# Row tile 0's exponentials first, masks in that order, and two matmuls of zeros in place of five, in a Macaron layer's attention stage

## The chip, the cores and the metric

The program runs on the 8 cores of one Trainium2 chip, each core on its own share of the tokens, with no traffic between cores. The metric is the device time in microseconds (us) of the slowest core. Engines: TensorE (PE in rows, PEld its weight loads), VectorE (DVE), ScalarE (ACT), GpSimd (POOL) and SyncE (SP), which each work through their own list of instructions in order and wait for each other by semaphores.

## The reference

A layer of three blocks on x of 2 x 1024 tokens of 128 features: half a mixture of experts, an attention without projections, and half a mixture of experts again. The part that matters here is the attention:

```
x = x + 0.5 * ffn(layernorm(x))                  # 4 experts, top 2, exact gelu
n = layernorm(x)
probs = softmax(n @ n.T / sqrt(128))             # 1024 keys of the own sequence
small = probs < 0.01
casimir = (sum of probs where small) @ W.T       # the sum broadcast over features
sparse = where(small, 0, probs) / (its row sum + 1e-9)
x = x + sparse @ n + casimir * 0.01
x = x + 0.5 * ffn(layernorm(x))
```

## The kernel before

A core computes the first mixture for all 1024 tokens of its sequence (units 0 to 31), and then the attention and the second mixture for its own 256 tokens alone, which are two row tiles of 128: q = 0 and q = 1. Everything in the attention stage is cut by q. The 1024 keys come in three parts c: part 0 has 512 keys, part 1 has 256, and END (c = 2) has the last 256, whose normalised rows are ready last.

The stage, for each part: `normed_T(c)` transposes the normalised rows on TensorE (L559), `aT_copy(c)` copies them out of PSUM on ScalarE (L688, aT), `scores(c, q)` multiplies (L569), and `exp(c, q)` on ScalarE (L773, expS) takes the exponential and its row sum, the latter in an ACTIVATION_READ_ACCUMULATOR of its own. Then VectorE: `early_sum(q)` adds the sums of parts 0 and 1 (L1140, Z_early), `threshold(q)` adds END's and multiplies by 0.01 (L1146, Z_thresh), and `keep(q, i)` zeroes what lies below the threshold, piece by piece (L1153, kept). Tile 0 has three pieces, of 256, 256 and 512 keys, tile 1 has two of 512. `full_sum(q)` is a sum and a reciprocal (L1160, L1162), `kept_sums(q)` five tiny operations, `attention_vacuum(q)` adds the casimir part to X (L1181), and `attention_out(q)` adds the attention's result to X (L1188).

Each kept piece is transposed by TensorE (`kept_T(q, i)`, L576), copied by ScalarE (`keptT_copy(q, i)`, L688, keptT) and multiplied (`attend(q, i)`, L586). Then each tile is normalised again, transposed (`x_T`, L500), copied (`first_own_copy`, L936 for tile 0), and the second mixture runs to the end, on TensorE almost without a break, from the first `own_ups` (L427) at 73.36 us.

The order of the work is written out by hand in each engine's list. `SCORE_ORDER` gives the order of the scores on TensorE: (0,0), (0,1), (1,0), (END,0), (1,1), (END,1). `EXP_ORDER` gives the count of exponentials that a waiting instruction asks for, and agrees with the order of the calls on ScalarE. `keep_warm(n)` (L593) issues n matmuls of zeros, 256 columns each, into a bank that nobody reads: `WARM_FOR_MASK` of them between the last scores and the first `kept_T`, `WARM_FOR_COPY` of them ahead of the first `attend`.

Of the kernel before, what the change touches and what calls it, by code (L numbers as in the profile page):

```python
# [20 lines left out]
OT = 2  # L21
# [13 lines left out]
def build(nc, data, out):  # L35
# [36 lines left out]
    NPART = len(PARTS)  # L72
    END = NPART - 1
# [13 lines left out]
    PIECES = [[(0, N // 4), (N // 4, N // 2), (N // 2, N)], [(0, N // 2), (N // 2, N)]]  # L87
# [5 lines left out]
    ADDS_OF_FIRST = 4  # L93


    WARM_FOR_MASK, WARM_FOR_COPY = 5, 2

    OWN_EARLY = 3
    OWN_AHEAD = 2
# [26 lines left out]
    with ExitStack() as ctx:  # L126
# [120 lines left out]
        def keys(c):  # L247

            return slice(PARTS[c][0] * P, (PARTS[c][0] + PARTS[c][1]) * P)
# [65 lines left out]
        def scores_at(c, q):  # L315

            bank = (y_ps[:, 0, :], prep_ps[:])[q] if c == END else h_ps[:, OT * q + c, :]
            return bank[:, 0:PARTS[c][1] * P]

        SCORE_ORDER = [(0, q) for q in range(OT)] + [(c, q) for q in range(OT) for c in range(1, NPART)]  # L320
        EXP_ORDER = [(0, 0), (0, 1), (1, 0), (END, 0), (1, 1), (END, 1)]

        def scored(c, q):

            return SCORE_ORDER.index((c, q)) + 1

        def exp_count(c, q):

            return EXP_ORDER.index((c, q)) + 1

        def piece_count(q, i):

            return len(PIECES[0]) * q + i + 1

        def piece_ps(q, i):
            u = piece_count(q, i) - 1
            first, end = PIECES[q][i]
            return (h_ps[:, u, :] if u < NBUF else y_ps[:, 1, :])[:, 0:end - first]
# [47 lines left out]
        def _(pe):  # L386
# [29 lines left out]
            def own_ups(t):  # L416

                pe.wait_ge(own_xT_done, t + 1)
                if t == 0:
                    pe.wait_ge(keptT_done, ALL_PIECES)  # L420
                for u in range(FFN1_UNITS, FFN1_UNITS + OWN_EARLY):
                    _, e, ks, _, n, _ = UNITS[u]
                    if t > 0:
                        pe.wait_ge(own_gelu, t * (u - FFN1_UNITS + 1))
                    for i, k in enumerate(ks):
                        cols = slice((k % HT) * P, (k % HT + 1) * P)
                        last = mm(h_ps[:, u % NBUF, i * n + t * P:i * n + (t + 1) * P], w1_raw(e)[:, cols],  # L427
                                  own_xT[:, t * P:(t + 1) * P], start=True, stop=True)
                    last.then_inc(own_up if t < OT - 1 else h_up, 1)
# [13 lines left out]
            def rows_down(u, tiles):  # L443

                _, _, ks, _, n, share = UNITS[u]
                for t in tiles:
                    for i, k in enumerate(ks):
                        last = mm(rows_ps(share, t), h_full[:, u % NBUF, i * n + t * P:i * n + (t + 1) * P], w2_raw[:, k, :],  # L448
                                  start=(k % HT == 0 and (t == 0 or share in (LAST_ROW_SHARE, LAST_SHARE))),
                                  stop=(k % HT == HT - 1 and (t == n // P - 1 or share in (LAST_ROW_SHARE, LAST_SHARE))))  # L450
                    if u == len(UNITS) - 1 and t < OT - 1:
                        last.then_inc(own_rows_ps, 1)
                    if u == END_UNITS[-1] and t < OT - 1:
                        last.then_inc(end_rows_ps, 1)
                if OT - 1 in tiles:
                    last.then_inc(h_used, 1)
# [229 lines left out]
        def _(act):  # L686
            def copy(dst, src):
                return nc.scalar.activation(dst, src, ACT.Copy)  # L688
# [5 lines left out]
            def load_gelu_table():  # L694

                act.wait_ge(ones_done, 1)
                nc.scalar.activation(table_warm[:], ones[:, 0:1], ACT.Gelu)
# [69 lines left out]
            def aT_copy(c):  # L767
                act.wait_ge(aT_ps, c + 1)
                copy(aT[:, keys(c)], aT_ps_of(c)).then_inc(aT_done, 1)

            def exp(c, q):
                act.wait_ge(score_ps, scored(c, q))
                nc.scalar.activation(expS[:, q, keys(c)], scores_at(c, q), ACT.Exp, scale=SCALE,  # L773
                                     accum_out=Z_part[:, q, c:c + 1]).then_inc(exp_done, 1)

            def keptT_copy(q, i):
                act.wait_ge(keptT_ps, piece_count(q, i))
                first, end = PIECES[q][i]
                copy(keptT[:, q, first:end], piece_ps(q, i)).then_inc(keptT_done, 1)
# [43 lines left out]
            normalise_part1()  # L823
            exp(0, 0)
            aT_copy(1)
            exp(0, 1)
            aT_copy(END)
            exp(1, 0)
            exp(END, 0)
            exp(1, 1)  # L830
            exp(END, 1)
            for q in range(OT):
                for i in range(len(PIECES[q])):
                    keptT_copy(q, i)
            load_gelu_table()
            for u in range(OWN_AHEAD):
                early_gelu(FFN1_UNITS + u, 0)
# [76 lines left out]
        def _(dve):  # L914
# [222 lines left out]
            def early_sum(q):  # L1137

                dve.wait_ge(exp_done, exp_count(END - 1, q))
                ve.tensor_tensor(Z_early[:, q:q + 1], Z_part[:, q, 0:1], Z_part[:, q, 1:2],  # L1140
                                 ALU.add).then_inc(z_early_done, 1)

            def threshold(q):
                dve.wait_ge(z_early_done, q + 1)
                dve.wait_ge(exp_done, exp_count(END, q))
                ve.tensor_scalar(Z_thresh[:, q:q + 1], Z_part[:, q, END:END + 1], Z_early[:, q:q + 1], THRESH, ALU.add,  # L1146
                                 ALU.mult).then_inc(thresh_done, 1)

            def keep(q, i):
                if i == 0:  # L1150
                    dve.wait_ge(thresh_done, q + 1)
                first, end = PIECES[q][i]
                ve.scalar_tensor_tensor(out=kept[:, q, first:end], in0=expS[:, q, first:end], scalar=Z_thresh[:, q:q + 1],  # L1153
                                        in1=expS[:, q, first:end], op0=ALU.is_ge, op1=ALU.mult,
                                        accum_out=kept_part[:, q, i:i + 1]).then_inc(kept_done, 1)

            def full_sum(q):

                one = slice(q, q + 1)
                ve.tensor_tensor(Z[:, one], Z_part[:, q, END:END + 1], Z_early[:, one], ALU.add).then_inc(att_small[q], 1)  # L1160
                dve.wait_ge(att_small[q], 1)
                ve.reciprocal(inv_Z[:, one], Z[:, one]).then_inc(att_small[q], 1)  # L1162

            def kept_sums(q):

                one = slice(q, q + 1)
                dve.wait_ge(kept_done, piece_count(q, len(PIECES[q]) - 1))
                ve.tensor_reduce(kept_sum[:, one], kept_part[:, q, 0:len(PIECES[q])], AX.X, ALU.add).then_inc(att_small[q], 1)
                dve.wait_ge(att_small[q], 3)
                ve.tensor_tensor(vac[:, one], Z[:, one], kept_sum[:, one], ALU.subtract).then_inc(att_small[q], 1)  # L1170
                ve.scalar_tensor_tensor(out=den[:, one], in0=Z[:, one], scalar=SUM_EPS, in1=kept_sum[:, one],
                                        op0=ALU.mult, op1=ALU.add).then_inc(att_small[q], 1)
                dve.wait_ge(att_small[q], 4)
                ve.tensor_tensor(vac_share[:, one], vac[:, one], inv_Z[:, one], ALU.mult).then_inc(att_small[q], 1)
                dve.wait_ge(att_small[q], 5)
                ve.reciprocal(inv_den[:, one], den[:, one]).then_inc(att_small[q], 1)

            def attention_vacuum(q):
                dve.wait_ge(w_sum_done, 1)
                dve.wait_ge(att_small[q], 6)  # L1180
                ve.scalar_tensor_tensor(out=X[:, q, :], in0=w_sum_all[:], scalar=vac_share[:, q:q + 1], in1=X[:, q, :],  # L1181
                                        op0=ALU.mult, op1=ALU.add).then_inc(att_vac, 1)
# [46 lines left out]
            for u in range(FFN1_UNITS):  # L1229
# [23 lines left out]
                if u in (18, 19, 21, 22):  # L1253
                    i = (18, 19, 21, 22).index(u)
# [45 lines left out]
            keep(0, 1)  # L1300
            early_sum(1)
            keep(0, 2)
            threshold(1)
            full_sum(0)
            keep(1, 0)
            kept_sums(0)
            attention_vacuum(0)
            keep(1, 1)
            full_sum(1)
            attention_out(0)  # L1310
            own_norm_start(0)
# [64 lines left out]
```

## Time and profile before

| | us |
|---|---|
| median of 3 runs | 91.12 (91.01 to 91.2) |
| the profiled execution's own time | 92.05 |
| its span on the slowest core, 5 | 90.3 |
| spans of the eight cores | 88.5 to 90.3 |
| PE / DVE / ACT / POOL busy in that span | 84.5 / 65.9 / 58.8 / 20.6 |
| granted TensorE clock | 1.000 on six cores, 0.998 on cores 0 and 6 |

The span is from the first to the last instruction of core 5 in one profiled execution; 1.75 us of that execution's time lie around it. Times in the sections below are us from the start of core 5's span. The attention stage is the stretch from about 60 to 73 us.

### The profile page before, as it was taken

What the parts mean: (1) busy time and instruction counts of PE and PEld (TensorE: products, weight loads), DVE (VectorE), ACT (ScalarE), POOL (GpSimd) and SP (SyncE); (2) the same over time, 40 slices, a digit from 0 to 9 for tenths busy, and PEclk for the clock granted to TensorE, in tenths of its full rate; (3) what the DMA queues carried; (4) which work ended last, traced back from release to release, by engine and by line L of the source; (5) the groups of instructions that cost most, each with busy time, mean ns of one, the idle gap of its engine ahead of it and who ended that gap; (6) DMA issues with size and microseconds to landing.
All of it is one profiled execution on the core that took longest, in us unless ns stands there. A gap on an engine that the chain in (4) does not pass through costs nothing.

```text
span 90.3 us, 1511 instructions; the slowest of 8 cores (88.5 to 90.3 us)
## 1 busy us (share of the span) xinstructions
PE 84.5 (94%) x498; PEld 71.8 (80%) x498; DVE 65.9 (73%) x225; ACT 58.8 (65%) x127; POOL 20.6 (23%) x33
## 2 busy tenths in 40 slices
PE   3999769999999999999999999999999999999990
PEld 3769568866878887877888899995679979999980
DVE  2375057979999898799998978998289871894241
ACT  0733299886979769696868664846875557839210
POOL 5060054280000068583241002207000201000000
PEclk9999999999999999999999999999999999999999
DMA  0979670004720004720000000000000000000001
GB/s 10 269 182 239 193 267 37 0 1 61 305 116 4 0 0 65 305 102 0 0 0 7 0 0 0 0 0 0 0 0 11 0 0 0 0 7 0 0 0 58
DMA packets 2719, 5.05 MB, mean 56 GB/s; under 512 B 536, under 2 KB 1432, under 8 KB 2456
## 3 DMA queue, kind: packets, MB, share of 16 engines
q1 hardware_dynamic: 2136, 4.56, 17.6%
q10 hardware_dynamic: 576, 0.41, 1.5%
q8 instruction: 4, 0.07, 0.3%
q14 instruction: 3, 0.02, 0.1%
HBM read 4.80 MB, written 0.16 MB: 55 GB/s over the span
## 4 chain that ended last, share of the span: by engine, by line
PE 74%; DMA 11%; DVE 7%; ACT 3%; SPq 1%; issue 1%
DMA w_raw<-data 11%; PE h_ps L413 9%; PE h_ps L407 8%; PE h_ps L410 8%; PE y_ps L448 8%; PE y_ps L487 7%; PE y_ps L489 6%; PE y_ps L488 6%; PE y_ps L484 4%; PE h_ps L427 3%; PE y_ps L586 2%; PE h_ps L576 2%; PE prep_ps L586 2%; DVE X L1108 2%; ACT expS L773 1%; DVE aN L930 1%
## 5 line engine op out<-in xcount | busy, mean ns | idle before, releaser
L1046 DVE TENSOR_TENSOR h_lo<-h_ps,h_hi 128x512 fp32r<-128x512 f32 x24 | 16.4, 684 | 2.2 <-ACT h_ps L711 1.9
L707 ACT ACTIVATE h_hi<-h_ps,w_in_sb 128x512 fp32r<-128x512 f32 x19 | 13.1, 691 | 6.0 <-PE h_ps L413 5.6
L711 ACT ACTIVATE h_ps<-h_ps,w_in_sb 128x512 f32<-128x512 f32 x24 | 15.8, 659 | 0.8 <-PE h_ps L413 0.8
L407 PE MATMUL h_ps<-xT_hi,w_hi 128*128 128x512 f32 (+1 forms) x40 | 14.8, 371 | 0.0
L413 PE MATMUL h_ps<-xT_lo,w_hi 128*128 128x512 f32 (+1 forms) x40 | 14.3, 356 | 0.0
L711 ACT ACTIVATE h_full<-h_ps,w_in_sb 128x256 f32<-128x256 f32 x26 | 10.5, 474 | 5.4 <-PE h_ps L413 5.4
L410 PE MATMUL h_ps<-xT_hi,w_lo 128*128 128x512 f32 (+1 forms) x40 | 13.9, 348 | 0.0
L448 PE MATMUL y_ps<-w_raw,h_full 128*128 128x128 f32 x88 | 11.0, 276 | 0.0
L448 PEld LDWEIGHTS y_ps<-w_raw,h_full 128*128 128x128 f32 x88 | 10.4, 192 | 0.1
L487 PE MATMUL y_ps<-h_hi,w_lo 128*128 128x512 f32 x24 | 9.9, 412 | 0.2 <-issue 0.2
L489 PE MATMUL y_ps<-h_hi,w_hi 128*128 128x512 f32 x24 | 9.5, 395 | 0.0
L488 PE MATMUL y_ps<-h_lo,w_hi 128*128 128x512 f32 x24 | 9.5, 395 | 0.0
L413 PEld LDWEIGHTS h_ps<-xT_lo,w_hi 128*128 128x128 f32 x40 | 7.5, 188 | 1.8 <-DVE xT_lo L951 0.7
L407 PEld LDWEIGHTS h_ps<-xT_hi,w_hi 128*128 128x128 f32 x40 | 7.5, 188 | 1.6 <-ACT xT_hi L688 0.4
L410 PEld LDWEIGHTS h_ps<-xT_hi,w_lo 128*128 128x128 f32 x40 | 7.5, 188 | 1.2
L860 POOL TENSOR_TENSOR w_lo<-w_in_sb,w_hi 128x512 fp32r<-128x512 f32 x3 | 3.9, 1285 | 18.5 <-DVE y_sum L1060 12.5
L878 POOL TENSOR_TENSOR ffn_rstd<-ffn_mean_var,neg_half 128x2 f32<-128x2 f32 (+2 forms) x5 | 3.7, 734 | 15.0 <-DVE ffn_mean_var L924 15.0
L598 PE MATMUL h_ps<-warm 128*128 128x512 f32 x13 | 5.3, 577 | 1.5 <-DVE warm L1197 1.5
L1108 DVE SCALAR_TENSOR_TENSOR X<-y_ps,row_gates,X 128x128 f32<-128x128 f32 x11 | 3.4, 344 | 4.0 <-PE y_ps L448 3.8
L865 POOL TENSOR_TENSOR w_lo<-w_raw,w_hi 128x512 fp32r<-128x512 f32 x4 | 5.1, 1290 | 2.9 <-DVE ffn_normed L930 2.5
L878 POOL TENSOR_TENSOR att_rstd<-att_mean_var,neg_half 128x1 f32<-128x1 f32 (+2 forms) x4 | 2.8, 705 | 12.3 <-DVE att_mean_var L924 12.3
L487 PEld LDWEIGHTS y_ps<-h_hi,w_lo 128*128 128x128 f32 x24 | 4.5, 188 | 1.3 <-issue 0.6
(159 smaller groups left out, 166.9 us busy)
## 6 DMA issues: line engine op xcount, KB each, us to landing
gate_all<-gate_dram SPq DMA_DIRECT2D x2, 1024.0 KB, 5.2
w_raw<-data SPq DMA_DIRECT2D x4, 256.0 KB, 10.3
w_in_sb<-data SPq DMA_DIRECT2D x3, 256.0 KB, 10.5
X<-data SPq DMA_DIRECT2D x2, 128.0 KB, 3.1
X<-data SPq DMA_DIRECT2D x1, 256.0 KB, 10.0
w_in_sb<-data ACTq DMA_DIRECT2D x1, 136.0 KB, 3.6
w_in_sb<-data ACTq DMA_DIRECT2D x1, 128.0 KB, 3.1
const_in<-data ACTq DMA_DIRECT2D x1, 70.0 KB, 9.7
```

The lines of the kernel that those rows point to most:

```text
L407: mm(ps, hi, hi_x, start=True, stop=False)
L410: mm(ps, lo, hi_x, start=False, stop=False)
L413: last = mm(ps, hi, lo_x, start=False, stop=True)
L448: last = mm(rows_ps(share, t), h_full[:, u % NBUF, i * n + t * P:i * n + (t + 1) * P], w2_raw[:, k, :], start=(k % HT == 0 and (t == 0 or ...
L487: mm(ps, w2_lo[:, k, :], hi, start=start, stop=False)
L488: mm(ps, w2_hi[:, k, :], lo, start=False, stop=False)
L489: last = mm(ps, w2_hi[:, k, :], hi, start=False, stop=stop)
L598: mm(h_ps[:, NBUF - 1, :], warm[:, 0:P], warm[:], start=True, stop=True)
L707: nc.scalar.activation(h_hi[:, b, cols], h_ps[:, b, cols], ACT.Gelu, bias=b1_col[:, k:k + 1])
L711: last = nc.scalar.activation(full[:, b, cols], h_ps[:, b, cols], ACT.Gelu, bias=b1_col[:, k:k + 1])
L878: gp.tensor_tensor(norm.rstd[:, t], norm.mean_var[:, t, 1], neg_half[:, t], ALU.pow).then_inc(norm.rstd_done, 1)
L1046: ve.tensor_tensor(h_lo[:, b, :], h_ps[:, b, :], h_hi[:, b, :], ALU.subtract).then_inc(h_lo_done, 1)
```

## The change

Three edits. On ScalarE the exponential of tile 1's part 0, `exp(0, 1)`, goes behind all three of tile 0, and `aT_copy(END)` so follows `aT_copy(1)` at once; the last exponential, `exp(END, 1)`, now stands behind the copy of tile 0's first transposed piece. On VectorE `full_sum(0)` goes ahead of `threshold(1)`, and `keep(1, 1)` goes right behind `keep(1, 0)`, ahead of the small operations of tile 0. On TensorE `WARM_FOR_MASK` falls from 5 to 2.

```
-    WARM_FOR_MASK, WARM_FOR_COPY = 5, 2
+    WARM_FOR_MASK, WARM_FOR_COPY = 2, 2
...
-        EXP_ORDER = [(0, 0), (0, 1), (1, 0), (END, 0), (1, 1), (END, 1)]
+        EXP_ORDER = [(c, q) for q in range(OT) for c in range(NPART)]
...
             exp(0, 0)
             aT_copy(1)
-            exp(0, 1)
             aT_copy(END)
             exp(1, 0)
             exp(END, 0)
+            exp(0, 1)
             exp(1, 1)
+            keptT_copy(0, 0)
             exp(END, 1)
-            for q in range(OT):
-                for i in range(len(PIECES[q])):
-                    keptT_copy(q, i)
+            keptT_copy(0, 1)
+            keptT_copy(0, 2)
+            for i in range(len(PIECES[1])):
+                keptT_copy(1, i)
...
             keep(0, 2)
+            full_sum(0)
             threshold(1)
-            full_sum(0)
             keep(1, 0)
+            keep(1, 1)
             kept_sums(0)
             attention_vacuum(0)
-            keep(1, 1)
             full_sum(1)
             attention_out(0)
```

ScalarE's list between the normalised rows of part 1 and the copies of the transposed pieces, before. The 128x512 exponentials are part 0's (tile 0's first), y_ps holds END's scores of tile 0 and prep_ps those of tile 1:

```order
L773 ACTIVATE expS,Z_part<-h_ps 128x512
L688 ACTIVATE aT<-y_ps 128x256
L773 ACTIVATE expS,Z_part<-h_ps 128x512
L688 ACTIVATE aT<-y_ps 128x256
L773 ACTIVATE expS,Z_part<-h_ps 128x256
L773 ACTIVATE expS,Z_part<-y_ps 128x256
L773 ACTIVATE expS,Z_part<-h_ps 128x256
L773 ACTIVATE expS,Z_part<-prep_ps 128x256
L688 ACTIVATE keptT<-h_ps 128x256 x2
```

The same place in the changed kernel:

```order
L773 ACTIVATE expS,Z_part<-h_ps 128x512
L688 ACTIVATE aT<-y_ps 128x256 x2
L773 ACTIVATE expS,Z_part<-h_ps 128x256
L773 ACTIVATE expS,Z_part<-y_ps 128x256
L773 ACTIVATE expS,Z_part<-h_ps 128x512
L773 ACTIVATE expS,Z_part<-h_ps 128x256
L688 ACTIVATE keptT<-h_ps 128x256
L773 ACTIVATE expS,Z_part<-prep_ps 128x256
L688 ACTIVATE keptT<-h_ps 128x256
```

The second 128x512 exponential moved down by three, and one copy of a transposed piece now stands ahead of the last exponential.

VectorE's list from tile 0's last piece to tile 0's small operations, before:

```order
L1153 SCALAR_TENSOR_TENSOR kept,kept_part<-expS,Z_thresh 128x512
L1146 TENSOR_SCALAR Z_thresh<-Z_part,Z_early 128x1
L1160 TENSOR_TENSOR Z<-Z_part,Z_early 128x1
L1162 RECIPROCAL inv_Z<-Z 128x1
L1153 SCALAR_TENSOR_TENSOR kept,kept_part<-expS,Z_thresh 128x512
L1168 TENSOR_REDUCE kept_sum<-kept_part 128x1
```

The same place in the changed kernel, whose lines are numbered two higher:

```order
L1155 SCALAR_TENSOR_TENSOR kept,kept_part<-expS,Z_thresh 128x512
L1162 TENSOR_TENSOR Z<-Z_part,Z_early 128x1
L1164 RECIPROCAL inv_Z<-Z 128x1
L1148 TENSOR_SCALAR Z_thresh<-Z_part,Z_early 128x1
L1155 SCALAR_TENSOR_TENSOR kept,kept_part<-expS,Z_thresh 128x512 x2
L1170 TENSOR_REDUCE kept_sum<-kept_part 128x1
```

Tile 1's threshold now comes right ahead of tile 1's first mask, and both its masks stand together.

## Rows read from the trace of the kernel before

**Rows 1.** The page's head.
```profile
span 90.3 us, 1511 instructions; the slowest of 8 cores (88.5 to 90.3 us)
```

**Rows 2.** Chain that ended last, 61 to 73.2 us: start, length, what.
```profile
64.19 0.28 ACT aT L688
64.51 0.70 PE y_ps L569 x2
...
70.53 0.53 PE y_ps L576 x4
```

**Rows 3.** Timeline of ScalarE, 63.2 to 65.6 us: start, length, operation [idle before <-releaser].
```profile
63.22 0.39 ACT L688 ACTIVATE aT<-y_ps 128x256 f32<-128x256 f32 x1
63.50 0.59 ACT L773 ACTIVATE expS<-h_ps 128x512 f32<-128x512 f32 x1
...
64.07 0.39 ACT L688 ACTIVATE aT<-y_ps 128x256 f32<-128x256 f32 x1
64.40 0.38 ACT L773 ACTIVATE expS<-h_ps 128x256 f32<-128x256 f32 x1
...
65.25 0.38 ACT L773 ACTIVATE expS<-y_ps 128x256 f32<-128x256 f32 x1 [0.38 <-PE y_ps L569]
```

**Rows 4.** Timeline of TensorE's matmuls, 63.2 to 66.7 us.
```profile
63.25 0.38 PE L559 MATMUL y_ps<-ident,aN 128*128 128x128 f32 x2
...
63.66 0.70 PE L569 MATMUL h_ps<-aT 128*128 128x256 f32 x2
...
65.05 0.59 PE L569 MATMUL h_ps<-aT 128*128 128x256 f32 x2
...
65.72 0.94 PE L593 MATMUL y_ps<-warm 128*128 128x256 f32 x5
```

**Rows 5.** Timeline of VectorE, 64.9 to 71 us.
```profile
64.90 0.16 DVE L1140 TENSOR_TENSOR Z_early<-Z_part 128x1 f32<-128x1 f32 x1 [1.17 <-ACT expS L773]
...
65.83 0.21 DVE L1146 TENSOR_SCALAR Z_thresh<-Z_part,Z_early 128x1 f32<-128x1 f32 x1 [0.77 <-ACT expS L773]
...
66.08 0.48 DVE L1153 SCALAR_TENSOR_TENSOR kept<-expS,Z_thresh 128x256 f32<-128x256 f32 x1
...
66.49 0.48 DVE L1153 SCALAR_TENSOR_TENSOR kept<-expS,Z_thresh 128x256 f32<-128x256 f32 x1
...
66.97 0.74 DVE L1153 SCALAR_TENSOR_TENSOR kept<-expS,Z_thresh 128x512 f32<-128x512 f32 x1
...
67.64 0.21 DVE L1146 TENSOR_SCALAR Z_thresh<-Z_part,Z_early 128x1 f32<-128x1 f32 x1
67.76 0.15 DVE L1160 TENSOR_TENSOR Z<-Z_part,Z_early 128x1 f32<-128x1 f32 x1
...
68.03 0.73 DVE L1153 SCALAR_TENSOR_TENSOR kept<-expS,Z_thresh 128x512 f32<-128x512 f32 x1
...
69.60 0.75 DVE L1153 SCALAR_TENSOR_TENSOR kept<-expS,Z_thresh 128x512 f32<-128x512 f32 x1
...
70.67 0.35 DVE L1188 SCALAR_TENSOR_TENSOR X<-y_ps,inv_den,X 128x128 f32<-128x128 f32 x1
```

**Rows 6.** Timeline of TensorE's weight loads and ScalarE's copies, 66.6 to 72.7 us.
```profile
66.62 0.20 PEld L576 LDWEIGHTS h_ps<-ident,kept 128*128 128x128 f32 x2 [0.17 <-DVE kept L1153]
...
67.10 0.79 ACT L688 ACTIVATE keptT<-h_ps 128x256 f32<-128x256 f32 x2 [0.52 <-PE h_ps L576]
...
67.54 0.52 PEld L586 LDWEIGHTS y_ps<-aN,keptT 128*128 128x128 f32 x4
...
68.86 0.47 PEld L576 LDWEIGHTS h_ps<-ident,kept 128*128 128x128 f32 x4
...
72.64 0.14 PEld L500 LDWEIGHTS y_ps<-ident,ffn_normed 128*128 128x128 f32 x1 [0.15 <-DVE ffn_normed L930]
```

**Rows 7.** Busy time by stretch: stretch, length, engines (x instructions), granted clock, DMA.
```profile
66.00:68.00 2.00, 2.00 (x16) 1.59 (x15) 1.93 (x11) 1.35 (x6) 0.00 (x0) 1.00 0.01 4
```

**Rows 8.** The same view of core 0, the end of its span.
```profile
88.00:89.20 1.20, 0.00 (x0) 0.00 (x0) 0.00 (x0) 0.00 (x0) 0.00 (x0) 0.87 0.19 55
```

## The prediction

> **What bounds the kernel now.** First the page's head [rows 1]: core 5 is the slowest, by up to 1.8 us. In the timelines of the other seven cores the attention stage shows the same spacings as on core 5, only its start differs; so a gain inside the stage comes to every core, and I work on core 5 alone. DMA is idle in the stage and no part of it.
>
> Second, the chain of waits through the stage [rows 2]. The reader is to see that it crosses ScalarE once more at 64.19 (the copy of the last keys, aT of END), then goes to TensorE for END's scores of tile 0 at 64.51. Behind that the chain is written down as TensorE all the way, since TensorE's matmuls stand shoulder to shoulder; but part of those are the five matmuls of zeros, which nobody needs. What truly drives this stretch has to be read from the timelines.
>
> Third, ScalarE and TensorE side by side [rows 3, 4]. The transposes of END start at 63.25 and take 0.38, so they end at 63.63. The copy of them starts at 64.07, because ScalarE is in tile 1's 128x512 exponential since 63.50. So the last keys lie in PSUM for 0.44 us, and END's scores (64.51), the exponential of them (65.25, with 0.38 us of idle ahead of it) and the threshold of tile 0 (65.83, VectorE idle for 0.77 ahead of it [rows 5]) all stand behind it. This is the wait that the change goes at.
>
> Fourth, VectorE from there on [rows 5]: from 65.83 to tile 0's attention_out at 70.67 it has hardly a gap. TensorE's loads [rows 6] follow it: the first kept piece's at 66.62, released by VectorE. The multiplications start at 67.54, right after ScalarE's first copy. From there TensorE is full up to 72.64, where it waits 0.15 us for the normalised tile 0, thus again for VectorE. Both engines are tight here, and a gain has to reach both.
>
> **The change, part by part.**
>
> Scalar order, front. A copy may start 0.04 us behind the last matmul it waits for: 63.22 against an end at 63.18 in the part before, and an exponential likewise, 64.40 against 63.66 + 0.70 [rows 3, 4]. After a copy of 256 columns ScalarE takes the next operation 0.28 later (63.22 to 63.50), so it is free at 63.50, and aT of END can start at 63.67 in place of 64.07, which is 0.40 earlier. It ends at 64.06. END's scores of tile 0 could be loaded 0.05 later (aT of part 1 ended at 63.61 and its scores started at 63.66), so at 64.11, and with the 0.70 that a score takes from a standing start (64.51 to 65.21 [rows 2]) they would end at 64.81. Behind part 1's scores, which end at 64.36, they fit: a score starts up to 0.16 before the one ahead of it ends (65.05 against 65.21) and then takes 0.59, which gives 64.20 and 64.79. I take the later, so the exponential is at 64.85 in place of 65.25. **Term 1: 0.40 us earlier.** It carries over one to one to tile 0's threshold (65.43), its masks (65.68, 66.09, 66.57), the load of the first transposes (66.22), the first copy (66.70) and the first multiplication (67.14).
>
> Does tile 1's exponential, now late, hurt that? Spacings: 0.43 from exponential to exponential of 256 at most (65.25 to the next at 65.68, which itself waited for TensorE), 0.57 for 512 columns (63.50 to 64.07). So exp(0,1) at 65.28, exp(1,1) at 65.85; early_sum(1) is ready 0.50 later (64.40 to 64.90 [rows 3, 5]), at 66.35, and VectorE comes to it at 66.50. It costs nothing, with 0.15 us to spare.
>
> Scalar order, back. exp(END, 1) now stands behind the copy of tile 0's first piece. That copy starts at 66.70, ScalarE having been free since 66.28. The exponential follows 0.28 later, at 66.98; before it ran at 66.11. Tile 1's threshold can start 0.58 after it (65.25 to 65.83), at 67.56. What waits behind it on VectorE is everything of tile 1, and tile 0's small operations and attention_out too.
>
> Vector order. Tile 0's last mask starts at 66.57 and takes 0.67 (66.97 to 67.64); then Z at 67.24 and, past the reciprocal, the next operation 0.27 after it (67.76 to 68.03), so tile 1's threshold could start at 67.51. Its input is there at 67.56. From threshold to mask is 0.25 (65.83 to 66.08), so keep(1, 0) starts at 67.81 in place of 68.03. **Term 2: of the 0.40, 0.22 are left.** Where the 0.18 go: 0.13 because the dependent pair threshold and mask now stands back to back (before, the sum and the reciprocal covered it: 67.64 to 68.03 is 0.39 for the three, after it is 0.27 + 0.25 = 0.52), and 0.05 in the wait for the exponential.
>
> From keep(1, 0) to attention_out(0) VectorE has the same operations in another order, 68.03 to 70.67, and keep(1, 1), at 69.60 before, comes at 68.48. attention_out(0) is at 70.45. Is TensorE done by then? It needs keep(1, 0) for its transposes, loaded at 68.86 before; a load can come 0.06 behind a mask's end (66.62 against 66.08 + 0.48), so now at 67.81 + 0.73 + 0.06 = 68.60, 0.26 earlier. With the front 0.40 earlier TensorE would be there at 68.46, so it idles 0.14 us ahead of them. keep(1, 1) being early helps nobody: TensorE came to its transposes at 70.53 without a wait [rows 2], and comes to them now behind the same matmuls, 0.26 earlier. So the two arms keep 0.22 and 0.26, the smaller counts, and the transpose of normalised tile 0 is loaded at 72.42 in place of 72.64. Behind it the chain of waits is TensorE nearly alone to the last addition, with no DMA in it ahead of the output's, and all of it moves.
>
> The other copies: the second piece's is ready at 67.11 and starts behind exp(END, 1), between 67.35 and 67.41, some 0.1 us before it did (the pair ran 67.10 to 67.89). It is needed at 68.0. It costs nothing.
>
> Two matmuls of zeros for five. The five ran 65.72 to 66.66 in the gap, and the first kept load was released by VectorE, 0.17 idle ahead of it. With all 0.40 earlier, five would run to 66.26, against a first load at 66.22; two end near 65.8. So the three taken away are worth 0 to 0.04 on TensorE alone, and leave it idle from about 65.8 to 66.2. **Term 3: 0.**
>
> At one place a rule weighs against a row. The copy ahead of exp(END, 1) costs ScalarE 0.28 us by the row. The Trainium skill (ScalarE: Activation LUTs, What ACT_TABLE_LOAD costs) has an activation with immediate scale and bias at 186 ns plus 0.833 ns a column, and 93 ns of overlap with the next; for 256 columns that is an estimated 0.31 us, and the sum would be 0.19 us in place of 0.22. The row decides.
>
> **Sum.** -0.40 + 0.13 + 0.05 = -0.22 us. The profiled execution took 92.05, so it would take 91.83; the median of the runs shown is 0.93 lower, 91.12, and what lies between the two is outside of this stage, so 90.90. I take 0.2% (0.18 us) as about what a measurement can tell from no change; the forecast lies hardly over it. Bounds of the terms: term 1 between 0 (the slower rival below) and 0.44 (nothing between the end of the transposes and their copy); of the 0.18 lost behind it, 0.13 stands in VectorE's own list whatever the exponential does, and the wait is between 0 and 0.2 (the second rival).
>
> **The rivals.**
>
> All of term 1 arrives: 90.72. It takes that keep(1, 0) isn't the limit, so that TensorE's own queue sets the pace. For it: TensorE stood full from 67.54 to 72.5. Against: the transposes of tile 1 can't start before their mask, and the mask comes at 67.81 by rows on both of its inputs.
>
> Nothing arrives, 91.02 to 91.20: the threshold of tile 1 waits on a last exponential that comes 0.1 to 0.2 later than worked out. For it: exp(END, 1) is already the last input, 0.05 late, and each tenth it slips goes to the end one to one.
>
> Slower: the scores of END don't start early, for instance since TensorE holds them back behind part 1's. Then the first copy stays at 67.10, exp(END, 1) goes to 67.38, threshold(1) to 67.96 and keep(1, 0) to 68.21, 0.18 behind where it is: 91.30. It decides from the point where term 1 is under 0.18 us. Against it: the transposes of END end at 63.63 by their row.
>
> Clock: TensorE's granted clock is 1.00 in the stage, the 2.4 GHz level [rows 7]. In core 0 it fell only in the last stretch, 0.87 on the mean from 88.00 on [rows 8], with no matmul in it. If taking away zeros dropped it to 1.2 GHz here, the transposes and multiplications from 70.53 [rows 2] to 72.64 [rows 6], 2.1 us, would take about twice as long: 91.12 - 0.22 + 2.1 = 93.0. Already 0.22 us of such matmuls at the low level would eat the gain. Against: the added idle is 0.4 us in one place and 0.14 in another. The Trainium skill (TensorE: Matmul & The Clock Gate, HAM oscillation — how this bites in real kernels) holds that gaps on TensorE can bring its clock back to half and that this is then paid again and again; the two rows agree that it falls only where there is no matmul.
>
> **How the numbers follow.** Forecast 0.50; all of it 0.12; nothing 0.25; slower 0.09; clock 0.04. The predicted time is the forecast's, 90.90. The forecast lies so near the limit that I count 0.08 of its 0.50 as no change. Faster: 0.42 + 0.12 = 0.54; same: 0.25 + 0.08 = 0.33; slower: 0.13. The range takes in the first three cases, with the 0.1 us by which medians of this kernel wander (91.01 to 91.2): 90.62 to 91.22. The two slower cases, 0.13, stay out.
>
> **What would show it.** Right: aT's second copy starts 0.45 us behind the first (before: 0.85); END's exponential of tile 0 starts 1.63 behind that first copy (before: 2.03); tile 1's threshold with a small idle of about 0.05 released by ScalarE; the two 128x512 masks of tile 1 adjacent; a weight load of L576 for tile 1 idle about 0.14 and released by VectorE; from aT's first copy to the load of the normalised tile 0 9.20 us, before 9.42; clock 1.00. Wrong: threshold(1) idle for 0.2 or more, END's scores starting later than 1.05 us behind the first copy's start, or a stretch with clock under 1.00.

## The result

Over 22 executions of each, interleaved on the same chips, the changed kernel takes 90.87 us in the median (lowest 90.67), the kernel before 91.16 (lowest 91.00). The ratio is 0.9962, with a 95% interval from 0.9945 to 0.9978: faster by 0.4%, or 0.35 us, between 0.20 and 0.50. The forecast was 90.90, 0.22 us less than before. Executions in which the chip gave some cores a lower TensorE clock, like the one of the changed kernel at 100.77, stay out of the ratios; in four of the experiments below they were frequent, and the intervals there are wide.

Single executions wander by more than this effect, so most of what follows rests on one measure taken inside the trace, called **the stage** from here on: from the start of the first 256-column copy aT (ScalarE, L688) to the load of the transpose of normalised tile 0 (TensorE, L500). Before, it is 63.22 to 72.64 [rows 3, 6], 9.42 us. Over the eight cores it lies between 9.41 and 9.43, and in the changed kernel between 9.10 and 9.11. So the stage gained 0.30 to 0.33 us on every core (0.31 on core 5), and the total agrees with that within its interval.

### The profile page after: what moved, and what is told of

Its sections match the earlier page's. It is cut to its first block, busy times and chain, and to the rows that moved or that the text cites. A ratio compares the mean times of both kernels' runs of the same rounds, so it can differ in the third digit from the quotient of the medians.

```text
span 88.9 us, 1505 instructions; the slowest of 8 cores (88.6 to 88.9 us)
## 1 busy us (share of the span) xinstructions
PE 84.3 (95%) x495; PEld 72.0 (81%) x495; DVE 65.9 (74%) x225; ACT 58.5 (66%) x127; POOL 20.6 (23%) x33
## 4 chain that ended last, share of the span: by engine, by line
PE 86%; DVE 8%; issue 1%; ACT 1%; POOL 1%; DVEq 0%
PE y_ps L448 11%; PE h_ps L413 11%; PE h_ps L407 10%; PE h_ps L410 10%; PE y_ps L487 7%; PE h_ps L598 6%; PE y_ps L488 6%; PE y_ps L489 6%; PE y_ps L484 4%; PE h_ps L427 3%; DVE kept L1155 3%; PE h_ps L569 3%; ACT expS L773 1%; PE prep_ps L513 1%; PE h_ps L448 1%
## 5 line engine op out<-in xcount | busy, mean ns | idle before, releaser
L598 PE MATMUL h_ps<-warm 128*128 128x512 f32 x13 | 6.0, 630 | 1.5 <-DVE warm L1199 1.5
L598 PEld LDWEIGHTS h_ps<-warm 128*128 128x128 f32 x13 | 4.0, 328 | 2.3 <-DVE warm L1199 1.5
```

Source lines behind the costliest of these rows:

```text
L598: mm(h_ps[:, NBUF - 1, :], warm[:, 0:P], warm[:], start=True, stop=True)
```

## The profile after

The page's head, for [rows 1]. The span is 1.4 us shorter than before, but 1.0 of that lies ahead of the stage, which core 5 reached at 62.23 in place of 63.22; the other cores of the kernel before had reached it at 61.5 to 62.2 or so as well. It is the loading at the start of that one execution, not the change: the chain of the kernel before on core 5 holds a transfer of weights there (w_raw, 9.82 us from 2.10 on, so to 11.92), and the first multiplication that needs it (L484) ran at 11.97, where the other cores had it at 10.3 to 11.1.

```profile
span 88.9 us, 1505 instructions; the slowest of 8 cores (88.6 to 88.9 us)
```

ScalarE in the stage on core 5, the timeline that answers to [rows 3] (start, length, operation, idle before it and its releaser):

```profile
62.23 0.83 ACT L688 ACTIVATE aT<-y_ps 128x256 f32<-128x256 f32 x2
...
63.84 0.38 ACT L773 ACTIVATE expS<-y_ps 128x256 f32<-128x256 f32 x1
...
64.22 0.59 ACT L773 ACTIVATE expS<-h_ps 128x512 f32<-128x512 f32 x1
...
65.69 0.38 ACT L688 ACTIVATE keptT<-h_ps 128x256 f32<-128x256 f32 x1 [0.43 <-PE h_ps L576]
...
65.98 0.38 ACT L773 ACTIVATE expS<-prep_ps 128x256 f32<-128x256 f32 x1
```

The two copies of aT stand in one row of 0.83, so the second, which takes 0.38 or 0.39 itself, starts some 0.45 behind the first (forecast 0.45, before 0.85). END's exponential of tile 0 starts at 63.84, 1.61 behind the first copy (forecast 1.63, before 2.03). The last exponential comes after the copied piece, at 3.75 (forecast 3.76).

VectorE, for [rows 5], in core 5's time:

```profile
64.42 0.21 DVE L1148 TENSOR_SCALAR Z_thresh<-Z_part,Z_early 128x1 f32<-128x1 f32 x1 [0.35 <-ACT expS L773]
64.67 0.48 DVE L1155 SCALAR_TENSOR_TENSOR kept<-expS,Z_thresh 128x256 f32<-128x256 f32 x1
...
65.56 0.74 DVE L1155 SCALAR_TENSOR_TENSOR kept<-expS,Z_thresh 128x512 f32<-128x512 f32 x1
...
66.23 0.15 DVE L1162 TENSOR_TENSOR Z<-Z_part,Z_early 128x1 f32<-128x1 f32 x1
...
66.56 0.21 DVE L1148 TENSOR_SCALAR Z_thresh<-Z_part,Z_early 128x1 f32<-128x1 f32 x1
66.81 0.75 DVE L1155 SCALAR_TENSOR_TENSOR kept<-expS,Z_thresh 128x512 f32<-128x512 f32 x1
...
67.48 0.75 DVE L1155 SCALAR_TENSOR_TENSOR kept<-expS,Z_thresh 128x512 f32<-128x512 f32 x1
...
69.26 0.16 DVE L1164 RECIPROCAL inv_Z<-Z 128x1 f32<-128x1 f32 x1
69.36 0.35 DVE L1190 SCALAR_TENSOR_TENSOR X<-y_ps,inv_den,X 128x128 f32<-128x128 f32 x1
```

Counted from 62.23: tile 0's threshold at 2.19 (before 2.61), tile 1's at 4.33 (4.42), tile 1's first mask at 4.58 (4.81), the second at 5.25 (6.38), attention_out(0) at 7.13 (7.45). The second mask comes 1.13 earlier, and the end of the stage only 0.31.

TensorE, for [rows 4, 6], with ScalarE's copy of tile 0's last transposed piece (512 keys) between:

```profile
65.22 0.20 PEld L576 LDWEIGHTS h_ps<-ident,kept 128*128 128x128 f32 x2 [0.52 <-DVE kept L1155]
...
67.32 0.60 ACT L688 ACTIVATE keptT<-h_ps 128x512 f32<-128x512 f32 x1 [0.60 <-PE h_ps L576]
...
67.62 0.42 PEld L576 LDWEIGHTS h_ps<-ident,kept 128*128 128x128 f32 x4
68.00 0.97 PEld L586 LDWEIGHTS y_ps<-aN,keptT 128*128 128x128 f32 x8
68.11 1.06 PE L586 MATMUL y_ps<-aN,keptT 128*128 128x128 f32 x8
68.90 0.47 PEld L576 LDWEIGHTS y_ps<-ident,kept 128*128 128x128 f32 x4
...
71.34 0.14 PEld L500 LDWEIGHTS y_ps<-ident,ffn_normed 128*128 128x128 f32 x1 [0.30 <-DVE ffn_normed L932]
```

The load ahead of tile 0's first kept piece is idle for 0.52, where five zeros left 0.17. At the end of the stage TensorE waits 0.30 for VectorE, before 0.15 [rows 6]: without that wait it would have been ready at 8.81 in place of 9.27, 0.46 earlier, while the normalised tile, which decides, came 0.31 earlier.

Two waits of TensorE in the kernel before have no idle in their rows and show only when rows of different engines are laid side by side. The rows are ScalarE's copy of tile 0's last piece, the load of that piece's multiplications, tile 1's second mask [rows 5: 69.60 and 0.75] and the load of its transposes:

```profile
68.72 0.60 ACT L688 ACTIVATE keptT<-h_ps 128x512 f32<-128x512 f32 x1 [0.83 <-PE h_ps L576]
69.37 0.97 PEld L586 LDWEIGHTS y_ps<-aN,keptT 128*128 128x128 f32 x8
70.40 0.42 PEld L576 LDWEIGHTS y_ps<-ident,kept 128*128 128x128 f32 x4
```

The copy ends at 69.32 and the load that needs it starts 0.05 later; the mask ends at 70.35 and its load starts 0.05 later. Counted from the start of the stage, the load of the multiplications went from 6.15 to 5.77, 0.38 earlier, as the whole front did. The load of tile 1's second transposes went from 7.18 to 6.67.

The granted clock, for [rows 7], in stretches of 2 us (columns as there):

```profile
64.00:66.00 2.00, 1.68 (x11) 1.20 (x10) 1.61 (x8) 1.57 (x8) 0.00 (x0) 1.00 0.01 4
66.00:68.00 2.00, 2.00 (x18) 1.88 (x17) 1.93 (x8) 1.32 (x5) 0.00 (x0) 1.00 0.04 8
```

## The experiments

The times in the columns "mask", "stage" and "against before" are of core 5; on the eight cores of a kernel the stage differs by at most 0.03. "Mask" is tile 1's first mask, counted from the start of the stage.

| kernel | mask | stage | against before | ratio of the totals (95%) |
|---|---|---|---|---|
| before | 4.81 | 9.42 | | |
| the change | 4.58 | 9.11 | -0.31 | 0.9962 (0.9945 to 0.9978) |
| ScalarE's order alone | 5.00 | 9.51 | +0.09 | 1.0014 (0.9986 to 1.0042) |
| VectorE's order alone | 4.94 | 9.47 | +0.05 | 0.9996 (0.9971 to 1.0020) |
| two zeros alone | 4.80 | 9.41 | -0.01 | 1.0007 (0.9977 to 1.0038) |
| aT of END ahead, alone | 4.44 | 9.05 | -0.37 | 0.9943 (0.9909 to 0.9976) |
| the change, five zeros | 4.57 | 9.11 | -0.31 | 0.9897 (0.9775 to 1.0018) |
| the change, copy behind | 4.53 | 9.06 | -0.36 | 0.9921 (0.9858 to 0.9984) |
| that, masks as before | 4.39 | 9.01 | -0.41 | 0.9901 (0.9838 to 0.9965) |
| the change, no zeros | 4.57 | 9.10 | -0.32 | 0.9963 (0.9918 to 1.0008) |
| masks as before, again | 4.39 | 9.01 | -0.41 | 0.9950 (0.9922 to 0.9978) |
| the change, again | 4.57 | 9.10 | -0.32 | 0.9949 (0.9930 to 0.9968) |
| sum behind the mask | 4.73 | 9.52 | +0.10 | not measured, one trace |
| waits swapped | 4.57 | 9.08 | -0.34 | 0.9953 (0.9934 to 0.9972) |

The intervals of the four from "five zeros" to "no zeros" are wide, and only the stage tells these kernels apart. "Masks as before, again" is the kernel of "that, masks as before".

**Each part alone.** ScalarE's order alone: EXP_ORDER and the calls on ScalarE as changed, `WARM_FOR_MASK` 5, and

```
-            full_sum(0)
             threshold(1)
+            full_sum(0)
             keep(1, 0)
-            keep(1, 1)
             kept_sums(0)
             attention_vacuum(0)
+            keep(1, 1)
```

> The changed ScalarE order alone: masks and sums on VectorE as before, five matmuls of zeros. Measure: from the start of aT's first 256-column copy to the load of the normalised tile 0's transpose, 9.42 us before, 9.11 in the changed kernel. Theory 1 (ScalarE's order makes the gain, and tile 1's threshold then waits for the last exponential behind the copied piece): the threshold waits some 0.3 us, keep(1, 0) is only 0.09 earlier than before, but TensorE's part is 0.24 earlier, so 9.20 to 9.25, a gain of 0.20 in the total. Rival (the order of the masks carries it): no gain, 9.4.

Measured: 9.51, slower than before in the stage (the total can't be told from before), where 9.20 to 9.25 was expected. Neither theory had it. Tile 0's threshold is at 2.19 as in the changed kernel, so the front has all its gain. It is lost behind tile 1's threshold:

```profile
66.51 0.21 DVE L1148 TENSOR_SCALAR Z_thresh<-Z_part,Z_early 128x1 f32<-128x1 f32 x1 [0.23 <-ACT expS L773]
66.91 0.16 DVE L1162 TENSOR_TENSOR Z<-Z_part,Z_early 128x1 f32<-128x1 f32 x1 [0.19 <-issue]
...
67.19 0.73 DVE L1155 SCALAR_TENSOR_TENSOR kept<-expS,Z_thresh 128x512 f32<-128x512 f32 x1
```

The threshold waits until 4.32, as worked out. But the sum follows 0.40 behind it, not 0.12 as in [rows 5] (67.64 to 67.76), and 0.19 of that is idle without any wait that the profile shows. The mask is at 5.00, where the expectation had 4.72 (0.09 earlier than before). TensorE then waits for the second mask too, and with it the end of the stage:

```profile
69.56 0.42 PEld L576 LDWEIGHTS y_ps<-ident,kept 128*128 128x128 f32 x4 [0.22 <-DVE kept L1155]
```

Its load of the normalised tile has no idle ahead of it any more. So here TensorE's arm, released by keep(1, 1), ends the stage.

VectorE's order alone, the same diff with its signs turned, on the kernel before:

> The changed order of masks and sums on VectorE alone, on the kernel before. Theory 1: nothing is gained; tile 1's first mask starts 0.13 us later than before, since threshold and mask stand back to back, TensorE hardly notices, 9.42 to 9.45 in the measure, total 0 to 0.03 longer. Rival (keep(1, 1) earlier lets TensorE run on): 9.2 to 9.3 and a total 0.1 to 0.2 shorter.

Measured: the mask at 4.94, 0.13 later, exactly the price in the prediction; but the stage is only 0.05 longer. And it shows why attention_out(0) hides part of a delay. Here, as in the changed kernel, it starts 0.11 or 0.10 behind tile 1's reciprocal:

```profile
69.99 0.16 DVE L1162 RECIPROCAL inv_Z<-Z 128x1 f32<-128x1 f32 x1
70.10 0.35 DVE L1188 SCALAR_TENSOR_TENSOR X<-y_ps,inv_den,X 128x128 f32<-128x128 f32 x1
```

In the kernel before it started 0.21 behind the reciprocal, which a row not shown so far has at 70.46 (attention_out(0) is at 70.67 [rows 5]):

```profile
70.46 0.16 DVE L1162 RECIPROCAL inv_Z<-Z 128x1 f32<-128x1 f32 x1
```

So before, VectorE stood some 0.10 us there for TensorE's multiplications of tile 0: their row ends at 70.54, 0.13 ahead of attention_out(0), where it ends 0.19 ahead in the changed kernel (69.17 to 69.36).

TensorE gains by this order as well. It waits 0.30 at the end in place of 0.15, so it was ready 0.10 earlier than before, though tile 1's first mask came 0.13 later. Between its loads for tile 1's two masks lie 1.28 us here and in the changed kernel (67.62 to 68.90), 1.54 before (68.86 to 70.40).

Two zeros alone (`WARM_FOR_MASK` from 5 to 2 on the kernel before):

> Two matmuls of zeros for the mask instead of five, nothing else. Theory 1: no change, 9.42 in the measure, clock 1.00, since the first kept piece's load was released by VectorE. Rival (the five held the front up): up to 0.17 shorter. Rival (clock): a stretch with a granted clock under 1.00 and 1 us or more longer.

Measured: 9.41, nothing. The change with five zeros again (2 to 5):

> The changed kernel with five matmuls of zeros again. Theory 1: 0 to 0.04 us longer than the changed kernel (9.11 to 9.15 in the measure), so 0.25 to 0.3 below before. Rival (two in place of five is part of the gain): the measure at 9.2 or above.

Measured: 9.11, the same as with two. And with none at both places (`WARM_FOR_MASK, WARM_FOR_COPY = 0, 0`):

> The changed kernel with no matmuls of zeros at either place. Theory 1 (they are filler for the clock alone, and the work around keeps it up): the same time as the changed kernel within 0.05, clock 1.00 throughout. Rival (clock): a stretch of the attention stage or behind it with a granted clock under 1.00, and 1 us or more longer.

Measured: 9.10, and with no zeros at all a stretch of core 5's stage in which TensorE is busy for only 1.45 us of 2 still shows the full clock:

```profile
63.00:65.00 2.00, 1.45 (x8) 0.95 (x6) 1.14 (x5) 1.82 (x8) 0.00 (x0) 1.00 0.00 0
```

None of the zeros behind the scores is worth anything here, nor costs anything.

**What the front needs.** One line moved on the kernel before, the exponentials in their old order:

```
             exp(0, 0)
             aT_copy(1)
+            aT_copy(END)
             exp(0, 1)
-            aT_copy(END)
             exp(1, 0)
```

> On the kernel before, the copy aT of END goes ahead of exp(0, 1); the exponentials keep their order among each other, and masks and zeros stay. Theory 1 (the wait of END's transposes for their copy is what the change removes): END's exponential of tile 0 starts 1.61 to 1.72 after the first copy (before 2.03), and since the last exponential is not behind a copied piece, tile 1's threshold waits for nothing: 9.05 to 9.12 in the measure and 0.3 to 0.37 off the total, as much as the whole change or more. Rival (the exponentials of tile 0 must all be in front): at most 0.1 off.

Measured: 9.05, 0.37 off, in the stage more than the whole change (the intervals of the two totals overlap). ScalarE's timeline:

```profile
61.88 0.83 ACT L688 ACTIVATE aT<-y_ps 128x256 f32<-128x256 f32 x2
...
62.61 0.59 ACT L773 ACTIVATE expS<-h_ps 128x512 f32<-128x512 f32 x1
...
63.53 0.39 ACT L773 ACTIVATE expS<-y_ps 128x256 f32<-128x256 f32 x1
```

Tile 1's long exponential fits whole into the time in which END's scores are made: END's exponential is at 1.65, against 1.61 with all of tile 0 in front. The copy's place is what counts, the order of the exponentials 0.04 us.

**What the back costs.** The changed kernel with

```
-            keptT_copy(0, 0)
             exp(END, 1)
+            keptT_copy(0, 0)
```

> The changed kernel with the copy of tile 0's first transposed piece back behind the last exponential. Theory 1: ScalarE runs the last exponential before the piece is ready and still takes up the copy in time, tile 1's threshold loses its wait of 0.06 us, 9.05 in the measure, 0.35 below before. Rival (the copy ahead of the exponential is needed): the first multiplication and all behind it come 0.05 to 0.1 later than in the changed kernel, 9.2.

Measured: 9.06, the last exponential at 2.91 in place of 3.75 and the first copied piece at 3.47, where it was at 3.46. The copy ahead of the exponential bought nothing and cost 0.05. The same kernel with the masks as before:

> The changed ScalarE order with the copy behind the last exponential, two matmuls of zeros, and VectorE's list as before. Theory 1: the threshold finds its input ready right behind keep(0, 2) and the sum and the reciprocal cover the way from it to the mask: tile 1's first mask starts 4.39 us after aT's first copy (4.81 before, 4.58 changed), attention_out(0) then follows TensorE, 9.00 in the measure, 0.40 below before, the whole of term 1. Rival (TensorE or the small operations take it back): as the changed kernel, 9.1.

Measured: 9.01, the mask at 4.39, as worked out. VectorE:

```profile
66.20 0.21 DVE L1148 TENSOR_SCALAR Z_thresh<-Z_part,Z_early 128x1 f32<-128x1 f32 x1
66.33 0.15 DVE L1162 TENSOR_TENSOR Z<-Z_part,Z_early 128x1 f32<-128x1 f32 x1
...
66.59 0.73 DVE L1155 SCALAR_TENSOR_TENSOR kept<-expS,Z_thresh 128x512 f32<-128x512 f32 x1
```

(from this kernel's second run; the stage starts at 62.20.) Sum and reciprocal lie between threshold and mask and cover the way. The stage gained 0.41, as much as the front, since attention_out(0) waits for TensorE again: it starts 0.21 or 0.22 behind its reciprocal and 0.14 behind the end of TensorE's row for tile 0, as in the kernel before (0.21 and 0.13). Both kernels once more, side by side:

> The kernel with the changed ScalarE order, the copy behind the last exponential, two zeros and VectorE's list as before, once more, beside the changed kernel. If its 9.01 in the measure is worth what it says: 0.40 below before and 0.10 below the changed kernel, about 90.7. Rival (the gain is lost further down, or in the wander of the runs): the same as the changed kernel.

> The changed kernel itself beside the one above: 9.11 in the measure, 0.3 below before, about 90.85.

Measured: 90.68 and 90.73 in the median, 9.01 and 9.10 in the stage. Both are faster than the kernel before in the totals too, since neither interval reaches 1. The 0.09 us between the two is plain in the stage and can't be told from zero in the totals.

**The pause.** In ScalarE's order alone, where the sum came 0.40 behind a threshold that had waited. Tile 0's sum moved behind tile 1's first mask:

```
             threshold(1)
-            full_sum(0)
             keep(1, 0)
+            full_sum(0)
```

> As the ScalarE order alone, with tile 0's sum and reciprocal behind tile 1's first mask in place of between threshold and mask. In the run with ScalarE's order alone tile 1's threshold waited for ScalarE, and the sum behind it started 0.40 us after it (0.19 of it idle) where it had been 0.12 before. Theory A (that pause falls to an operation that itself waits for nothing; one that waits for the threshold's result starts 0.25 after it): the mask at 4.57 us after aT's first copy, the measure at 9.36. Rival B (the pause comes behind any operation that had to wait): the mask at 4.7 or later, the measure at 9.5.

Measured: as B says, the mask at 4.73 and the stage at 9.52. The mask now stands right behind the threshold, and the pause has moved to it:

```profile
66.30 0.21 DVE L1148 TENSOR_SCALAR Z_thresh<-Z_part,Z_early 128x1 f32<-128x1 f32 x1 [0.24 <-ACT expS L773]
66.71 0.75 DVE L1155 SCALAR_TENSOR_TENSOR kept<-expS,Z_thresh 128x512 f32<-128x512 f32 x1 [0.19 <-DVE Z_thresh L1148]
```

The mask came 0.27 earlier than with ScalarE's order alone, and the stage is no shorter. The second mask, keep(1, 1), is at 6.57 in both kernels, and TensorE's load for it waits:

```profile
69.36 0.42 PEld L576 LDWEIGHTS y_ps<-ident,kept 128*128 128x128 f32 x4 [0.48 <-DVE kept L1155]
```

So in these two kernels the first mask alone does not set the end; the second does, behind everything that VectorE has ahead of it.

The chain of waits of ScalarE's order alone has one entry more than the timelines, that of VectorE's own queue:

```profile
66.04 0.37 ACT expS L773 x2
66.41 0.03 issue
66.44 0.02 DVEq L1147
66.46 0.05 issue
66.51 0.21 DVE Z_thresh L1148
66.72 0.19 issue
```

L1147 is the second of the threshold's two waits, the one for the exponentials. It is not part of the threshold's instruction but stands ahead of it in the queue. The Trainium skill (Perfetto Trace Analysis, Identifying Dependency Chains) has this: an instruction that waits for several engines may get extra semaphore instructions put ahead of it for the further waits; the row agrees. So the last experiment lets the other wait, which is long over, be the separate one, on ScalarE's order alone:

```
-                dve.wait_ge(z_early_done, q + 1)
                 dve.wait_ge(exp_done, exp_count(END, q))
+                dve.wait_ge(z_early_done, q + 1)
```

> ScalarE's changed order alone, with the two waits of the threshold written in the other order (first that for the exponentials, then that for the early sum). In that kernel's trace the wait for the exponentials stands as an entry of VectorE's own queue ahead of the threshold, and after the threshold the next operation, of whatever kind, came only 0.40 us after the threshold's start, 0.19 of it idle. Theory B1 (VectorE's queue stands still in that entry and has nothing ready behind the threshold): with the waits swapped the pause goes, tile 1's mask is at 4.65 to 4.72 us after aT's first copy in place of 5.00, and the measure at 9.15 to 9.25, as first expected for the ScalarE order alone. Rival B2 (the pause hangs on the place in VectorE's list or on the length of the wait): 5.0 and 9.5 again.

Measured: 9.08 where it was 9.51. Two lines swapped are worth 0.43 us, more than B1 had (the mask at 4.57 in place of 4.65 to 4.72, the stage 9.08 in place of 9.15 to 9.25).

```profile
66.34 0.21 DVE L1148 TENSOR_SCALAR Z_thresh<-Z_part,Z_early 128x1 f32<-128x1 f32 x1 [0.16 <-ACT expS L773]
66.47 0.15 DVE L1162 TENSOR_TENSOR Z<-Z_part,Z_early 128x1 f32<-128x1 f32 x1
...
66.74 0.73 DVE L1155 SCALAR_TENSOR_TENSOR kept<-expS,Z_thresh 128x512 f32<-128x512 f32 x1
```

It waits for ScalarE still (0.16 idle), but the sum is 0.13 behind it again, and from threshold to mask it is 0.40 in place of 0.68. The thresholds come earlier as well, which B1 did not have. Tile 0's is at 2.12 in place of 2.19; 0.07 is what the queue's entry (0.02) and the issue behind it (0.05) add up to in the chain above. Tile 1's is at 4.17 in place of 4.32: the first copied piece and the last exponential come 0.07 earlier, and the threshold follows that exponential by 0.50 in place of 0.58. The two parts, 0.28 and 0.15, make the 0.43. That the pause goes with the swap is shown; B1's reason for it, a queue with nothing ready behind the entry, is not. The swap was not tried on the changed kernel itself or on the best one, so what it adds there is open.

## Why the prediction came out right, and what in it was off

*Term 1, 0.40 us earlier.* Right: 2.61 to 2.19 for tile 0's threshold, 0.42, and the copy that makes it is shown by itself (9.05 with that one line moved).

*Tile 1's exponential hurts nothing.* Right: tile 0's last mask, behind early_sum(1), is at 3.33, 0.89 behind the first mask as before (66.08 to 66.97).

*The last exponential behind the copied piece, and term 2: 0.22 of 0.40 are left at tile 1's first mask.* Right to the hundredth or so: 3.75, 4.33 and 4.58 against 3.76, 4.34 and 4.59. Both halves of the loss are shown: 0.13 for threshold and mask back to back (VectorE's order alone, 4.81 to 4.94), 0.05 for the wait (copy behind, 4.58 to 4.53).

*From keep(1, 0) to attention_out(0) the same 2.64 us.* This is the term that was mis-sized, by 0.09: it is 2.55 (66.81 to 69.36). I took 68.03 to 70.67 as VectorE's own work. Some 0.10 of it was a wait for TensorE's multiplications of tile 0, whose last row ends at 70.54; attention_out(0)'s row shows no idle. So in the kernel before attention_out(0) hung on TensorE's arm, and I had asked only whether TensorE would be done by then.

*TensorE's arm keeps 0.26.* Wrong from the second load on. The load for tile 1's first mask came as worked out, 0.25 earlier (5.64 to 5.39, forecast 5.38), though its row shows no idle of 0.14, as I had expected, but only a gap of 0.08 without a releaser. The multiplications behind it had stood for ScalarE's copy of tile 0's last piece, which moves with the front, and their row ends 0.38 earlier (7.32 to 6.94). So the wait of attention_out(0) fell away, and the sum is -0.31 in place of -0.22.

*keep(1, 1) early helps nobody.* Right in its effect on this kernel, wrong in its reason. The mask is 1.13 earlier and the end follows VectorE's chain; what TensorE gains stands as 0.30 of idle ahead of the last load. But TensorE did not come to these transposes without a wait before: their load stood 0.05 behind the mask's end. In the three kernels with this mask late and the threshold behind the copied piece, the load waits for it by 0.22 (ScalarE's order alone), 0.48 (sum behind the mask) and 0.23 (waits swapped), and the end of the stage follows.

*Zeros: 0.* Right at every count tried, 0, 2 and 5, and the clock stayed at 1.00 in the stage, which takes the clock rival away. The rival in which all of term 1 arrives wasn't this kernel, but the one with the copy behind and the old masks is just that: 0.41.

*Each tenth that the last exponential slips goes to the end one to one.* Wrong, though it decided nothing here. In the changed kernel the wait is 0.05 and no pause follows. With VectorE's old order the threshold waits some 0.3 us, and the pause behind it costs as much again: 0.28 in the mask over what the rows gave. So VectorE's order, which I priced as a loss of 0.13, is what keeps this change from being a loss: ScalarE's order alone, 9.51, against 9.11. The sum and the reciprocal ahead of the threshold fill the time in which it would have waited, and keep(1, 1) no longer holds TensorE back; no run has one of these two without the other. The change pays in the one list for what it does in the other; with the last exponential ahead of the copy, neither is needed.

*The total.* That the median, 90.87, lies only 0.03 from 90.90 is in part luck. The stage gained 0.09 more than the forecast, and the kernel before, side by side, was at 91.16 and not at 91.12.

## What to carry to other kernels

Look for the one transfer or copy that lies ready while its engine does something less urgent; here a single line moved gives more than a reordering of two engines around it. Before an operation is put ahead of another in a list, ask what the other one feeds: the exponential behind a copy was input to the second busiest engine's next step. Before a wait is ruled out because a row shows no idle, compare its start with the ends of all that it needs: three waits of about 0.1 us were hidden so in the kernel before. And when an instruction waits for two things, see in the queue's own rows which of the waits is apart from it, and try to let that be the one that is over first; it was worth 0.43 us in the one kernel where it was tried.

## What the runs showed of the hardware that was not expected

A threshold on VectorE whose late wait stands as an entry of its own in the queue was followed by 0.19 us of idle, whatever came next, on every core (stage 9.50 to 9.52 in two kernels); with the late wait on the instruction itself the idle is gone and the threshold starts 0.07 or 0.08 sooner behind its exponential. What stays open is when the pause comes: tile 0's threshold has the same entry, as the chain of the changed kernel shows, waits 0.77 us in the kernel before and 0.35 in the changed one, and its mask follows 0.25 behind it both times, with no pause.

```profile
64.35 0.02 DVEq L1147
64.38 0.05 issue
64.42 0.22 DVE Z_thresh L1148
64.65 0.03 issue
```
